# First expert product with the weights as the stationary operand, copied per tile on chip, and inputs laid out by the host

### Which function is being tuned?

```python
h = layernorm(x)
e_k = leaky(einsum('bid,bjd->bij', h * a_k, h))        # k = 0..3
alpha = sigmoid(e_k where adj == k + 1, else -big)
x = x + einsum('bij,bjd->bid', alpha, h) + bias
h = layernorm(x)
probs = softmax(h @ gate_w + gate_b); top 2 of 16, normalised
expert(e, h) = (silu(h @ w1[e]) * (h @ w2[e])) @ w3[e]   # 128 -> 256 -> 128
x = x + sum over the two experts of prob * expert(e, h)
```

### What does the change do?

- The first product has the weights of the expert as its stationary operand, in four blocks of 128 columns, and the transposed tile (128 columns) moving. Its result is the hidden layer with features on partitions, so it goes into the second product without transposes.
- VectorE copies the 128x512 f32 weights of a tile's expert from `w12` into a ring of four buffers `wt` with a fixed address, after it has loaded the experts' numbers of eight tiles into registers.
- ScalarE's copy per tile shrinks from 128x384 to 128x128; the hidden layer has a ring of four buffers, and the tile is through one slot earlier (DEPTH 3).
- The transposes of the adjacency (four a group) and ScalarE's copy of them are gone: the host hands `adj` over with its two node axes exchanged, and VectorE builds the masks from `adjb`.
- The host also lays out `x`, `adj`, the weights and the output with the partition first, and token rows in `expert_rows` are numbered so that a partition's eight rows of a group lie side by side. Each partition's part of a load of `x` or `adj`, and of a store, is 2 KB in one piece (was 512 B), of a load of `expert_rows` 4 KB (was 1 KB).

```diff
-DEPTH = 4
+DEPTH = 3
+HRING = 4
+WRING = 4
...
+        wt = [sb(f"wt{r}", [P, 2 * HID]) for r in range(WRING)]
...
-        xh = [sb(f"xh{b}", [P, 3 * P]) for b in range(2)]
+        xT = [sb(f"xT{b}", [P, P]) for b in range(2)]
-        hid = [sb(f"hid{b}", [P, HID]) for b in range(2)]
+        hid = [sb(f"hid{r}", [P, HID]) for r in range(HRING)]
...
-            y_g = y[0:2 * TOKENS, :].rearrange("(g p c) d -> p g (c d)", p=P, c=2)
+            y_g = y[0:2 * TOKENS, :].rearrange("(u p r) d -> p u (r d)", p=P, r=2 * GB)
...
-            sp.dma_start(w12v[:, :, 0, :], w1.rearrange("e d h -> d e h")).then_inc(s_w, 16)
-            sp.dma_start(w12v[:, :, 1, :], w2.rearrange("e d h -> d e h")).then_inc(s_w, 16)
...
+            sp.dma_start(w12[:, :], w12d).then_inc(s_w, 16)
+            sp.dma_start(w3s[:, :], w3d).then_inc(s_w, 16)
...
-                    wait(pe, s_adjb, u + 1)
-                    wait(pe, s_adjT, u)
-                    wait(pe, s_rt, u * RT - (3 * RT - 1))
-                    for g in range(GB):
-                        last = nc.tensor.transpose(adjTp[:, g * P:(g + 1) * P], adjb[:, g * P:(g + 1) * P], identb[:, :])
-                    last.then_inc(s_th, 1)
...
-                    if has(s, t_):
-                        wait(pe, s_hid, tile(s, t_) + 1)
-                        for h in range(2):
-                            last = nc.tensor.transpose(bXH[:, (1 + h) * P:(2 + h) * P], hid[t_ % 2][:, h * P:(h + 1) * P], ident[:, :])
-                    last.then_inc(s_tp, 1)
+                    wait(pe, s_xT, tile(s, x_))
+                    wait(pe, s_xg[x_ % RING], 16 * lap(s, x_, RING))
+                    nc.tensor.transpose(bX[:, 0:P], xg[x_ % RING][:, 0:D], ident[:, :]).then_inc(s_tp, 1)
                 if has(s, h_):
-                    e = expert(s, h_)
-                    wait(pe, s_xh, tile(s, h_) + 1)
+                    wait(pe, s_wt, tile(s, h_) + 1)
+                    wait(pe, s_xT, tile(s, h_) + 1)
                     wait(pe, s_hid, tile(s, h_) - 1)
-                    nc.tensor.matmul(bH[h_ % 2][:, :], xh[h_ % 2][:, 0:P], w12[:, bass.ds(e * (2 * HID), 2 * HID)],
-                                     start=True, stop=True).then_inc(s_hp, 1)
+                    for j in range(4):
+                        last = nc.tensor.matmul(bH[h_ % 2][:, j * P:(j + 1) * P], wt[h_ % WRING][:, j * P:(j + 1) * P],
+                                                xT[h_ % 2][:, :], start=True, stop=True)
+                    last.then_inc(s_hp, 1)
...
-                        last = nc.tensor.matmul(bO[:, 0:D], xh[(c - 1) % 2][:, (1 + h) * P:(2 + h) * P],
+                        last = nc.tensor.matmul(bO[:, 0:D], hid[o_ % HRING][:, h * P:(h + 1) * P],
                                                 w3s[:, bass.ds(e * (2 * D) + h * D, D)], start=(h == 0), stop=(h == 1))
...
-                    nc.scalar.activation(adjT[:, :], adjTp[:, :], ACT.Copy).then_inc(s_adjT, 1)
...
-                        nc.scalar.activation(xh[c % 2][:, lo:hi], bXH[:, lo:hi], ACT.Copy).then_inc(s_xh, 1)
+                        nc.scalar.activation(xT[x_ % 2][:, :], bX[:, 0:P], ACT.Copy).then_inc(s_xT, 1)
...
-                    wait(dve, s_adjT, u + 1)
+                    wait(dve, s_adjb, u + 1)
                     for k in range(KINDS):
-                        last = v.tensor_single_scalar(mask[:, k, :], adjT[:, :], float(k + 1), ALU.is_equal)
+                        last = v.tensor_single_scalar(mask[:, k, :], adjb[:, :], float(k + 1), ALU.is_equal)
...
                 if step == "F":
+                    if has(s, c):
+                        if (c + TPG * LAG) % TPG == 0 or not held_e:
+                            n = TPG if not isinstance(s, int) else min(TPG - (c + TPG * LAG) % TPG, TILES - tile(s, c))
+                            if not (isinstance(s, int) and u - 4 > GROUPS):
+                                wait(dve, s_list, u - 4)
+                            held_e[:] = nc.values_load_multi_w_load_instructions(
+                                tiles[0:1, 0, bass.ds(tile(s, c), n)], engines=[mybir.EngineType.DVE], min_val=0, max_val=E - 1,
+                                skip_runtime_bounds_check_because="the list holds experts only")[1]
+                        if isinstance(s, int) and tile(s, c) == 0:
+                            dve.wait_ge(s_w, 32)
+                        wait(dve, s_hp, tile(s, c - WRING) + 1)
+                        apart(dve)
+                        v.tensor_copy(wt[c % WRING][:, :], w12[:, bass.ds(held_e[(c + TPG * LAG) % TPG] * (2 * HID), 2 * HID)]).then_inc(s_wt, 1)
                     h_ = c - 2
                     if has(s, h_):
                         wait(dve, s_sl, tile(s, h_) + 1)
-                        wait(dve, s_tp, tile(s, h_) + 2)
-                        v.tensor_tensor(hid[h_ % 2][:, :], sl[h_ % 2][:, :], bH[h_ % 2][:, HID:2 * HID], ALU.mult).then_inc(s_hid, 1)
+                        wait(dve, s_o, tile(s, h_) - (HRING - 1))
+                        v.tensor_tensor(hid[h_ % HRING][:, :], sl[h_ % 2][:, :], bH[h_ % 2][:, HID:2 * HID], ALU.mult).then_inc(s_hid, 1)
...
+    laid = {
+        "x": inputs["x"].transpose(1, 0, 2),
+        "adj_t": inputs["adj"].transpose(2, 0, 1),
...
+        "w12": _np.stack([w1, w2], axis=1).transpose(2, 0, 1, 3).reshape(P, E * 2 * HID),
+        "w3": w3.reshape(E, 2, P, D).transpose(2, 0, 1, 3).reshape(P, E * 2 * D),
+    }
```

More of the change, by code:

```diff
@@ L44, with build @@
 X = mybir.AxisListType.X
-def build(nc, x, adj, a0, a1, a2, a3, bias, gate_w, gate_b, w1, w2, w3, out):
+def build(nc, x, adj, a0, a1, a2, a3, bias, gate_w, gate_b, w12d, w3d, out):
     xs = nc.dram_tensor("dispatched", [XS_ROWS, ROW], F32, kind="Internal").ap()
@@ L75, in build @@
         sc = sb("sc", [P, GB, KINDS, P])
-        adjT = sb("adjT", [P, GB * P], BF16)
         mask = sb("mask", [P, KINDS, GB * P], U16)
@@ L139, in build @@
         bE = ctx.enter_context(nc.psum_tensor("bE", [P, 2, 512], F32))
-        bT, bR, bH0, bH1, bXH, bO = [ps(n) for n in ("bT", "bR", "bH0", "bH1", "bXH", "bO")]
+        bT, bR, bH0, bH1, bX, bO = [ps(n) for n in ("bT", "bR", "bH0", "bH1", "bX", "bO")]
         bH = [bH0, bH1]
-        adjTp = bR[:, GB * P // 2:GB * P].bitcast(BF16)
         s_x = [sem(f"x_landed{b}") for b in range(2)]
@@ L158, in build @@
         s_sc = sem("h_scaled")
-        s_adjT = sem("adjT_copied")
         s_mask = sem("masks")
@@ L187, in build @@
         s_tp = sem("tile_transposed")
-        s_xh = sem("tile_transposes_copied")
+        s_xT = sem("tile_transpose_copied")
+        s_wt = sem("stage1_weights_copied")
         s_hp = sem("h_products")
@@ L248, in build @@
         NORMS = ("NB",)
-        LAST_S = (TILES - 1 + DEPTH + TPG * LAG) // (2 * TPG)
+        LAST_S = (TILES + DEPTH + TPG * LAG) // (2 * TPG)
         def walk(fn, s, first, last):
@@ L256, in walk @@
                         c = TPG * (b - LAG) + back
-                        if 2 * TPG * last + c >= 0 and 2 * TPG * first + c < TILES + DEPTH:
+                        if 2 * TPG * last + c >= 0 and 2 * TPG * first + c < TILES + DEPTH + 1:
                             fn("F", s, b, c)
@@ L304, in _ @@
         def _(sp):
-            x_g = x.rearrange("g p d -> p g d")
-            adj_g = adj.rearrange("g i j -> i g j")
             def load_x(u, b):
                 sp.dma_start(xall[:, bass.ds(u * (GB * D), GB * D)].rearrange("p (g d) -> p g d", g=GB),
-                             x_g[:, bass.ds(u * GB, GB), :]).then_inc(s_x[b], 16)
+                             x[:, bass.ds(u * GB, GB), :]).then_inc(s_x[b], 16)
             def load_adj(u, b):
                 sp.dma_start(adji[b][:, :].rearrange("p (g d) -> p g d", g=GB),
-                             adj_g[:, bass.ds(u * GB, GB), :]).then_inc(s_adj[b], 16)
+                             adj[:, bass.ds(u * GB, GB), :]).then_inc(s_adj[b], 16)
             held = []
-            y_g = y[0:2 * TOKENS, :].rearrange("(g p c) d -> p g (c d)", p=P, c=2)
+            y_g = y[0:2 * TOKENS, :].rearrange("(u p r) d -> p u (r d)", p=P, r=2 * GB)
             def load_y(g, r):
-                sp.dma_start(yin[r].rearrange("p g c d -> p g (c d)"), y_g[:, bass.ds(g * GB, GB), :]).then_inc(s_yin[r], 16)
+                sp.dma_start(yin[r].rearrange("p g c d -> p (g c d)"), y_g[:, bass.ds(g, 1), :].rearrange("p u r -> p (u r)")).then_inc(s_yin[r], 16)
             def early_load(q):
@@ L353, in _ @@
             load_adj(1, 1)
-            w12v = w12[:, :].rearrange("p (e w h) -> p e w h", e=E, w=2)
             sp.wait_ge(s_x[0], 16)
             load_x(2, 0)
-            sp.dma_start(w12v[:, :, 0, :], w1.rearrange("e d h -> d e h")).then_inc(s_w, 16)
-            sp.dma_start(w12v[:, :, 1, :], w2.rearrange("e d h -> d e h")).then_inc(s_w, 16)
-            sp.dma_start(w3s[:, :].rearrange("p (e c o) -> p e c o", e=E, c=2),
-                         w3.rearrange("e (c p) o -> p e c o", c=2)).then_inc(s_w, 16)
```

(62 more changed lines are left out.)

### What did one profiled run look like?

How to read it: one execution, slowest core, us unless ns; L and a number is a source line. 1 busy time by engine, 2 the same in 40 slices (tenths; PEclk the granted TensorE clock), 3 DMA queues, 4 the chain that set the end, 5 groups by cost and what they waited for, 6 DMA issues and landing times.

```text
span 887.7 us, 23413 instructions
## 1 busy us (share of the span) xinstructions
PE 748.1 (84%) x4551; PEld 508.1 (57%) x4584; DVE 583.3 (66%) x2980; ACT 591.0 (67%) x1458; POOL 559.7 (63%) x596
## 2 busy tenths in 40 slices
PE   5677769999998999999999999999998895099930
PEld 4565636666665666666666666666665674066620
DVE  5477767777776777777777777777767442045635
ACT  4375558778786878787878787877776564056720
POOL 2004454777767777777777777777777777745640
PEclk9999969999999999999999999999999998589975
DMA  8702232333323333333333333332222222189959
GB/s 258 209 25 64 68 83 79 98 97 98 97 92 95 95 98 95 96 97 96 95 95 98 95 95 95 98 96 85 77 74 76 78 80 70 51 253 308 321 182 325
DMA packets 132290, 104.09 MB, mean 117 GB/s; under 512 B 16016, under 2 KB 122512, under 8 KB 132224
## 3 DMA queue, kind: packets, MB, share of 16 engines
q1 hardware_dynamic: 97952, 59.06, 24.5%
q0 software_dynamic: 17376, 35.90, 11.1%
q10 hardware_dynamic: 16896, 8.39, 3.2%
HBM read 57.97 MB, written 45.32 MB: 116 GB/s over the span
## 4 chain that ended last, share of the span: by engine, by line
PE 46%; issue 15%; POOL 12%; DMA 10%; ACT 10%; DVE 3%; SPq 2%; ACTq 0%; DVEq 0%; POOLq 0%
PE bH L605 15%; PE bO L616 8%; PE bE L508 8%; POOL dispatched L458 5%; DMA dispatched<-hx,slot 5%; POOL expert_rows L473 5%; PE bXH L597 4%; PE bT L519 3%; PE bXH L593 3%; ACT hx L650 2%; ACT sc L645 2%; DMA dispatched<-padx 2%; PE bR L535 2%; DVE sel_lk L883 2%; PE bT L527 2%
## 5 line engine op out<-in xcount | busy, mean ns | idle before, releaser
L473 POOL DMA_INDIRECT expert_rows<-yo,xg x271 | 267.8, 988 | 128.1 <-issue 70.8
L458 POOL DMA_INDIRECT dispatched<-hx,slot x256 | 253.9, 992 | 109.9 <-issue 89.9
L605 PE MATMUL bH<-w,xh 128*128 x542 | 282.9, 604 | 0.1
L616 PEld LDWEIGHTS bO<-w3s,xh 128*128 128x128 f32 x1084 | 161.2, 192 | 146.5 <-issue 144.1
L1042 DVE TENSOR_TENSOR hid<-sl,bH 128x256 f32<-128x256 f32 x271 | 113.6, 419 | 136.8 <-ACT sl L724 128.3
L720 ACT ACTIVATE xh<-bXH 128x384 f32<-128x384 f32 (+1 forms) x274 | 136.2, 497 | 73.4 <-PE bXH L597 65.4
L616 PE MATMUL bO<-w3s,xh 128*128 x1084 | 169.4, 279 | 5.6 <-issue 3.4
L883 DVE COPY_PREDICATED sel_lk<-mask,bE 128x256 f32<-128x256 uint16 x256 | 113.1, 442 | 57.3 <-PE bE L508 37.9
L508 PE MATMUL bE<-sc,hT 128*128 128x512 f32 x256 | 127.4, 621 | 19.1 <-ACT hT L668 14.7
L724 ACT ACTIVATE sl<-bH 128x256 f32<-128x256 f32 x271 | 108.0, 399 | 41.2 <-PE bH L605 39.1
L728 ACT ACTIVATE yo<-bO,xg 128x128 f32<-128x128 f32 x271 | 104.2, 385 | 15.3 <-PE bO L616 8.4
(11 more groups left out here) (112 smaller groups left out, 954.2 us busy)
## 6 DMA issues: line engine op xcount, KB each, us to landing
xg<-dispatched SPq DMA_DIRECT2D x271, 65.0 KB
xall<-in_x SPq DMA_DIRECT2D x32, 256.0 KB
adji<-in_adj SPq DMA_DIRECT2D x32, 256.0 KB
sc<-expert_rows SPq DMA_DIRECT2D x16, 512.0 KB, 5.1
out_x<-xall ACTq DMA_DIRECT2D x32, 256.0 KB, 4.9
expert_rows<-yo,xg POOLq DMA_INDIRECT x271
w<-in_L_ffn_w SPq DMA_DIRECT2D x2, 2048.0 KB, 14.6
dispatched<-hx,slot POOLq DMA_INDIRECT x256
```

The source lines that it names most:

```text
L458: nc.gpsimd.indirect_dma_start(out=xs[:, :], out_offset=bass.IndirectOffsetOnAxis(ap=slot[b][:, n:n + 1], axis=0), in_=hx[b][:, n * ROW:(n ...
L473: nc.gpsimd.indirect_dma_start(out=y[:, :], out_offset=bass.IndirectOffsetOnAxis(ap=xg[o % RING][:, D:D + 1].bitcast(U32), axis=0), in_=yo ...
L605: nc.tensor.matmul(bH[h_ % 2][:, :], xh[h_ % 2][:, 0:P], w12[:, bass.ds(e * (2 * HID), 2 * HID)], start=True, stop=True).then_inc(s_hp, 1)
L616: last = nc.tensor.matmul(bO[:, 0:D], xh[(c - 1) % 2][:, (1 + h) * P:(2 + h) * P], w3s[:, bass.ds(e * (2 * D) + h * D, D)], start=(h == 0) ...
```

### How long did it take before?

| | before |
|---|---|
| median of 3 runs, us | 888.65 |
| the profiled execution's own time, us | 889.5 |
| its span, us | 887.7 |
| PE busy | 748.1 us (84%) |
| DVE busy | 583.3 us (66%) |
| ACT busy | 591.0 us (67%) |
| POOL busy | 559.7 us (63%) |
| DMA moved | 104.09 MB in 132290 packets, 122512 of them under 2 KB |
| stretch 850 to 888 us: DMA share, GB/s | 0.83, 271 |
| stretch 0 to 50 us: DMA share, GB/s | 0.71, 207 |

### Faster or slower?

Slower: a run takes 4.0% more time than it did.

| | before | after |
|---|---|---|
| median, us | 889.09 (4 runs) | 925.41 (4 runs, 921.48 to 928.42) |
| ratio, 95% interval | | 1.0404 (1.0360 to 1.0447) |
| profiled execution's own time, its span, us | 889.5, 887.7 | 926.29, 924.4 |
| PE, PEld busy, us | 748.1, 508.1 | 722.1, 611.4 |
| DVE, ACT, POOL busy, us | 583.3, 591.0, 559.7 | 670.4, 530.3, 577.4 |

The change made the kernel 4% slower. GpSimd writes one memset of `sel_lk` in each of the 32 groups, so the starts of these memsets measure the groups. Numbered from 0, groups 10 to 27 are the loop that every engine runs nine times, two groups an iteration, so that it jumps back eight times; the groups ahead of it and behind it are straight code.

What follows compares the result with a forecast made beforehand. GpSimd was taken to bound each steady group at 21.1 us, with VectorE just under. Savings of 11 (groups) + 7 (drain) + 3 (last loads, stores) + 2 (start) + 2 (mask chain) = 25 us took 888.6 to about 864 us, range 848 to 880.

Steps and rivals of the forecast that it cites:

- what VectorE pays: VectorE, steady groups: eight weight copies and the register loads raise its busy time from 16.8 to about 20 us a group.
- GpSimd sets a floor for the group: GpSimd, steady groups: sixteen indirect DMAs and a 0.8 us memset need 21.1 us a group, whatever TensorE gives back.
- the gain of 11 us: Steady part, 25 groups: at most 0.7 us a group can show, at most 18 us; 11 counted, since waits remain.
- TensorE gives back 1.4 us a group and more: TensorE, steady groups: first product 1.24 us a tile, hidden transposes gone; saves 1.4 us a group, some 0.3 more for adjacency.
- VectorE just fits: VectorE, steady groups: a 512-column copy takes 0.33 us, so about 20 us a group stays just under GpSimd's floor.
- The VectorE term: VectorE, each group: eight weight copies at 0.33 us, plus register loads, on top of 16.8 us busy.
- The register loads ahead of the copies: VectorE, each group: loads of experts' numbers, counted with eight copies in the rise from 16.8 to about 20 us.
- The other side: Steady groups: 0.6 us copies or slowed indirect DMAs make VectorE or GpSimd need 22.6 us; about 894 us, slower 0.12.
- Start, drain and end: Outside steady groups: drain 7 us, last loads and stores 3, start 2, shorter mask chain in the first groups 2.

### Why was the prediction wrong?

The prediction was 864 us; measured were 925.4. The step that failed is the one on what VectorE pays: it added the copies and the register loads to VectorE's busy time, found about 20 us a group, just under GpSimd's 21.1, and let the groups gain 11 us. In their place the 18 groups of the loop lost 48.8 us. The main cause is one that the sum did not contain: the change made VectorE's loop body 69 instructions longer (359 to 428), so that its code no longer stayed at hand and was fetched again at each of the eight jumps back. VectorE stood still for 4.2 us each time; between the branch that closes the loop and its next instruction passed 3.1 to 4.1 us, where it had been 0.2 us. TensorE stood still with it and came back at a granted clock of 0.50. With the loop of the changed kernel written out as straight code the kernel took 876.4 us, 49 us less, while the same edit to the kernel before changed nothing (889.99 beside 890.18 us). With the old loop's body untouched but moved by 48 of VectorE's instructions, code was fetched in each iteration, 2.9 to 3.5 us passed at each jump, and the kernel took 900.15 us. That the fetch at the jump is the cause is thus shown from both sides. Less is known of what brought the fetch about: the change also adds instructions ahead of VectorE's loop, so the longer body begins at another place too, and with this body moved by 60 instructions the waits stayed (922.7 us). Length and place were not separated. TensorE's loop body grew as well (667 to 750 instructions), but at the same jump it went on within 0.3 us.

The Trainium skill, page "Runtime: NRT & Kernel Launch", section "Instruction fetch mechanics", says that a taken branch to code outside the small window of pages that an engine holds must wait for a DMA fetch. The trace agrees: two packets of code are fetched at each jump back before VectorE's next instruction runs, and 49 us went with the jumps. Nothing here shows how large that window is; the packets here are 8 KB each.

Point by point:

- **GpSimd sets a floor for the group.** The prediction held that sixteen indirect DMAs and a memset need 21.1 us of GpSimd, whatever TensorE gives back. Right in its mechanism: with the loop written out a group takes 21.8 to 21.9 us, TensorE is busy 87 us of 100 (97 before), and next to nothing is gained: 393.9 us for 18 groups beside 395.5. VectorE, now busy 87 us of 100, is not what holds them: in straight code with copies of 8 columns in place of 512 the same groups took 393.0 us. Mis-sized was the gain of 11 us that it still counted for 25 groups; over these 18 it is 1.5 us. GpSimd goes on waiting about 0.7 us a group for ScalarE's `hx` rows (10.0 us in 300), and the scatters take 987 ns in place of 967, the others 1023 in place of 992.
- **TensorE gives back 1.4 us a group and more.** Right in direction: its busy time fell by 26 us, even with stretches at the half clock. Eight records of the first product take 1.08 us a tile in straight code (117.7/109), where 1.24 was assumed.
- **VectorE just fits.** The copy was taken as 0.33 us, from a mask of 16-bit elements; it took 0.44. The VectorE term was therefore 0.9 us a group too small. In straight code copies of 8 columns in place of 512 save 6 us of the whole kernel. In the changed kernel with its loop, where VectorE has a lost 4.2 us to catch up behind each jump, the same cut saves 17 us (925.4 to 908.5) and leaves the waits. The Trainium skill, page "VectorE: DVE Perf Modes", section "The TRN2 errata", gives a measured fixed term of about 150 cycles at 0.96 GHz beside the elements; with two f32 elements a cycle for such a copy, which the page's tier table states, an estimate from it is 0.42 us. The trace agrees, with a median of 0.427 us.
- **The register loads ahead of the copies.** The sum put them, with the copies, at some 3 us of VectorE's time a group. Named but not followed up was where they stand: one of the two in an iteration is at the head of the loop body, where nothing is queued ahead of it, and its 0.68 us add to the fetch.
- **The other side.** The prediction gave slower a chance of 0.12, through VectorE or GpSimd needing 22.6 us a group. The time went that way, but not for this reason: the same copies in straight code leave a group at 21.9 us. The right rival, a longer loop body, was not named. It could have been asked for beforehand: the trace of the kernel before shows no instruction packets for 350 us in the loop and many outside it, and the diff adds a copy with its offset, its wait and a semaphore increment sixteen times to VectorE's loop body, and two register loads.
- **Start, drain and end.** 14 us were counted outside the steady groups; the stretches ahead of and behind the loop gave 12.1 us (5.95, 1.09 and 5.11). The start gave more than expected, the drain with the last loads and stores 5 us in place of 10. How this is shared between the larger DMA pieces, the shorter mask chain and the first product was not measured.

The account, as far as runs separate it: outside the loop -12 us; in the loop +49 us, of which the straight version takes back all. Beside the same kernel in straight code, each of the eight jumps costs 6.3 us (444.3 us for the 18 groups beside 393.9) for a wait of 4.2. With copies of 8 columns it is 4.4 us (428.4 beside 393.0) for a wait of 4.7. This points to VectorE's backlog behind the wait as the excess; that part is argued. The share of TensorE's clock was not separated from that: it was at 0.50 after each of the eight waits, 0.92 in the mean from 200 to 600 us, and 1.00 over the same groups in straight code.

### What carries over to other kernels?

When a change adds instructions to an engine inside a hardware loop, count the loop's instructions and look at the instruction queues in the DMA list: a loop that fetched nothing and now fetches in every iteration waited here at each jump, and the wait was put down to "issue" or to another engine's result. The plainest sign is the time between the branch's record and that of the next instruction: 0.2 us before, 3.1 to 4.1 after. Straight code had no such waits here; so a change that "costs 4%" should be run once without the loop before it is dropped, for here the same change without the loop gained 1.4% (0.9806 to 0.9912). And before relieving the busiest engine, add up the second one with the gaps between its instructions: TensorE's 97 of 100 hid a GpSimd that was full.

### What did the runs show of the hardware that was not expected?

- The place of a loop in an engine's code matters, not only its length: 48 semaphore increments ahead of a 359-instruction loop brought instruction packets from 2 to 32 in 300 us, and 10 us in time (ratio 1.0056 to 1.0145).
- In the changed kernel's loop, packets of 8 KB came at distances of some 128 instructions of VectorE, and moving the loop by 60 moved them with it (six an iteration became five) while the wait stayed at 4.2 to 4.4 us.
- A wait of TensorE of 3.9 us was followed by 3 us at the 1.2 GHz level, in which eight matmul records took 1.90 us in place of 1.06.
